# A cross-attention kernel: zeroing and table copies of the setup rounds on GpSimd instead of VectorE

## The edit

GpSimd gets a `prepare_tables(i)` at the end of its round: the four memsets in rounds 0 to 3, the copies to `values` in 4 and 5, to `own_rows` in 6, and the three selection copies, one each, in rounds 9, 10 and 11. The same pieces leave VectorE's `prepare_main`. SyncE issues the load of the selection table at step 8 instead of 9, and waits for three selection copies instead of one signal ahead of the first loads of `x`.

```diff
-                        if n == 9:
+                        if n == 8:
                             sp.wait_ge(s_rawc, 3)
                             sp.dma_start(raw_c[:, 0:QUADS * REG], c_sel.rearrange("p q c -> p (q c)")).then_inc(s_sel, 16)
...
                         if i == 12:
-                            sp.wait_ge(s_selu, 1)
+                            sp.wait_ge(s_selu, 3)
                             load_x((None, 0, 1))
...
                     def prepare_main(i):
-                        n_z = 3 * 2 * QUADS * REG // 4
-                        if i < 4:
-                            nc.vector.memset(space[QD:P, i * n_z:(i + 1) * n_z].bitcast(fp32), 0.0).then_inc(s_zero, 1)
...
-                        if i == 6:
-                            dve.wait_ge(s_ones, 16)
-                            nc.vector.tensor_copy(values[0][:], raw_c[:, 0:VCOLS]).then_inc(s_rawc, 1)
-                        if i == 7:
-                            nc.vector.tensor_copy(values[1][:], raw_c[:, 0:VCOLS]).then_inc(s_rawc, 1)
-                        if i == 8:
-                            nc.vector.tensor_copy(
-                                own_rows[:].rearrange("p t (n c) -> p (t n) c", n=SLOTS),
-                                raw_c[:, 0:VCOLS].rearrange("p (n c) -> p n c", c=SLOT)[:, :, 2:SLOT]).then_inc(s_rawc, 1)
-                        if i == 11:
-                            dve.wait_ge(s_sel, 16)
-                            dve.wait_ge(s_zero, 4)
-                            for n in range(3):
-                                last = nc.vector.tensor_copy(keys[64:P, n, 1, :, :],
-                                                             raw_c[64:P, 0:QUADS * REG].rearrange("p (q c) -> p q c", q=QUADS))
-                            last.then_inc(s_selu, 1)
...
                 def _(pool):
+                    def prepare_tables(i):
+                        n_z = 3 * 2 * QUADS * REG // 4
+                        if i < 4:
+                            nc.gpsimd.memset(space[QD:P, i * n_z:(i + 1) * n_z].bitcast(fp32), 0.0).then_inc(s_zero, 1)
+                        if i == 4:
+                            pool.wait_ge(s_ones, 16)
+                        if i in (4, 5):
+                            nc.gpsimd.tensor_copy(values[i - 4][:], raw_c[:, 0:VCOLS]).then_inc(s_rawc, 1)
+                        if i == 6:
+                            nc.gpsimd.tensor_copy(
+                                own_rows[:].rearrange("p t (n c) -> p (t n) c", n=SLOTS),
+                                raw_c[:, 0:VCOLS].rearrange("p (n c) -> p n c", c=SLOT)[:, :, 2:SLOT]).then_inc(s_rawc, 1)
+                        if i == 9:
+                            pool.wait_ge(s_sel, 16)
+                            pool.wait_ge(s_zero, 4)
+                        if i in (9, 10, 11):
+                            nc.gpsimd.tensor_copy(keys[64:P, i - 9, 1, :, :],
+                                                  raw_c[64:P, 0:QUADS * REG].rearrange("p (q c) -> p q c", q=QUADS)
+                                                  ).then_inc(s_selu, 1)
+
                     for i in range(NI):
...
                         pool.wait_ge(s_kt, i + 1)
                         nc.gpsimd.memset(k_tails[:, CB * i:CB * (i + 1)].rearrange("p b s q k -> p (b s q k)").bitcast(fp32), 0.0
                                          ).then_inc(s_kz, 1)
+                        prepare_tables(i)
```

## The computation

```python
q = _split_heads(x @ w_q, 20)
out_text = _merge_heads(_sdpa(q, _split_heads(text @ w_k, 20), _split_heads(text @ w_v, 20)))
mask_ip = _ip_mask(bbox, ...)          # 0 or -10000 for each row and image token
out_ip = _merge_heads(_sdpa(q, k_ip, v_ip, mask=mask_ip))
out = (out_text + out_ip) @ w_out + b_out + x
```

## The kernel as it stood

| what | value |
|---|---|
| median of the runs | 1208.27 us |
| profiled execution: its time, its span | 1210.46 us, 1208.6 us |
| busy in the span: PE, DVE, ACT, POOL | 94%, 83%, 74%, 71% |
| stretch of the rounds 1 to 15 in the trace | about 59 to 210 us |
| span of a round with none of the work in question | 151.34 to 160.43, 191.40 to 200.70 and 200.70 to 210.00 us: 9.1 to 9.3 us |
| VectorE memsets L1285, 64x3270 | four, 11.1 us in all |
| VectorE copy to own_rows L1299 | 2.3 us |
| GpSimd in a round: context load issues, tail copy 64x520, memset 64x520 | 2.05, 0.66, 0.53 us |
| GpSimd memset L1484, 64x4760, once at 71.38 us | 4.11 us |
| SyncE's queue (SPq) from 151.18 us to about 240 us | issues back to back, but for a wait of 2.2 us for a store of values |
| key load landing and TensorE's max scores after it | DMA keys 235.05 to 237.0 us, then PE ps_m |

### Its profile

The page is one execution under the profiler, slowest core; times in us unless marked ns, Lnnn a source line. Parts: engine busy times, 40 slices in busy tenths (PEclk is TensorE's granted clock), DMA queues, the critical chain, the costliest instruction groups (busy, mean ns, idle before and its releaser), DMA issues.

```text
span 1208.6 us, 34030 instructions
## 1 busy us (share of the span) xinstructions
PE 1141.8 (94%) x12734; PEld 1109.6 (92%) x12734; DVE 999.3 (83%) x1937; ACT 898.3 (74%) x1923; POOL 855.6 (71%) x996
## 2 busy tenths in 40 slices
PE   6999899498988999999999999999999999999995
PEld 5899899388988999999999999999999999999994
DVE  5699987488888888888888888888888888888872
ACT  2344344278877888888888888888888888888882
POOL 0143241067766888888888888888888888888895
PEclk9999999799999999999999999999999999999998
DMA  6299797744454555554555555555555555555431
GB/s 181 62 192 211 143 203 146 130 94 110 95 109 105 116 115 117 126 115 115 117 121 119 122 119 120 123 119 117 116 116 116 118 122 116 115 121 120 111 84 45
DMA packets 341747, 146.93 MB, mean 122 GB/s; under 512 B 280784, under 2 KB 332944, under 8 KB 340304
## 3 DMA queue, kind: packets, MB, share of 16 engines
q1 hardware_dynamic: 338896, 137.40, 51.9%
q0 software_dynamic: 2688, 7.34, 1.8%
HBM read 83.79 MB, written 39.90 MB: 102 GB/s over the span
## 4 chain that ended last, share of the span: by engine, by line
PE 81%; DVE 7%; issue 2%; ACT 2%; SPq 2%; POOL 2%; DMA 0%; POOLq 0%; DVEq 0%; ACTq 0%
PE ps_a L854 16%; PE ps_o L925 12%; PE ps_b L854 11%; PE ps_s L895 9%; PE ps_s L901 9%; PE ps_m L876 9%; PE ps_k L209 4%; PE ps_v L209 2%; PE ps_a L840 2%; PE ps_a L940 2%; DVE k_stage L1192 1%; PE ps_m L883 1%; PE ps_b L841 1%; PE ps_b L941 1%; SPq L635 1%
## 5 line engine op out<-in xcount | busy, mean ns | idle before, releaser
L1505 POOL TENSOR_TENSOR prob_lo<-prob,prob_hi 128x512 f16<-128x512 f32 (+1 forms) x448 | 542.6, 1222 | 152.1 <-ACT prob_hi L1135 152.0
L1134 ACT ACTIVATE prob<-ps_s 128x512 f32<-128x512 f32 (+1 forms) x448 | 257.3, 574 | 38.9 <-PE ps_s L901 34.2
L895 PE MATMUL ps_s<-q_hi_lo,keys 128*128 128x256 f32 x960 | 246.9, 296 | 11.2 <-DMA q_hi_extra<-q_hi_lo 10.1
L1135 ACT ACTIVATE prob_hi<-ps_s 128x512 f16<-128x512 f32 (+1 forms) x448 | 257.0, 574 | 0.0
L901 PE MATMUL ps_s<-q_hi_extra,keys 128*128 128x256 f32 x960 | 234.9, 282 | 0.3 <-ACT q_hi_extra L1088 0.3
L1366 DVE TENSOR_REDUCE stats<-ps_m 128x8 f32<-128x552 f32 x320 | 231.0, 722 | 0.0
L925 PE MATMUL ps_o<-values,prob_hi 128*128 128x68 f16 (+7 forms) x3584 | 200.4, 192 | 1.6 <-DVE heads L1406 1.5
L925 PE MATMUL ps_o<-values,prob_lo 128*128 128x68 f16 (+3 forms) x1792 | 190.4, 192 | 0.0
L925 PEld LDWEIGHTS ps_o<-values,prob_hi 128*128 128x128 f16 x3584 | 174.3, 97 | 13.1 <-issue 1.6
L895 PEld LDWEIGHTS ps_s<-q_hi_lo,keys 128*128 128x128 f32 x960 | 173.4, 191 | 11.9 <-DMA q_hi_extra<-q_hi_lo 10.4
L876 PE MATMUL ps_m<-keys,q_hi_lo 128*128 128x308 f32 x640 | 160.6, 333 | 16.6 <-DVE stats L1366 14.6
(11 more groups left out here) (188 smaller groups left out, 2881.9 us busy)
## 6 DMA issues: line engine op xcount, KB each, us to landing
x_in<-in_x_dram SPq DMA_DIRECT2D x64, 320.0 KB, 3.0
q_hi_extra<-q_hi_lo SPq DMA_DIRECT2D x64, 320.0 KB, 3.3
x_keep<-in_x_dram SPq DMA_DIRECT2D x64, 320.0 KB, 3.5
out_dram<-y SPq DMA_DIRECT2D x128, 160.0 KB, 1.8
k_scratch<-k_stage SPq DMA_DIRECT2D x16, 770.0 KB, 6.0
keys<-k_scratch SPq DMA_DIRECT2D x256, 48.1 KB, 2.2
ctx_in<-in_ctx_dram POOLq DMA_DIRECT2D x56, 128.0 KB, 5.8
keys<-k_scratch SPq DMA_DIRECT2D x256, 24.1 KB, 2.2
```

What stands on the lines that cost most here:

```text
L895: mm(ps, keys[:, n, 0, quad, c:c + P], q_hl[n][:, quad, :], start=i == 0, stop=False)
L1134: nc.scalar.activation(prob[:, s, 0:w], ps_s[(b[1] + s) % 2][:, 0:w], ACT.Exp)
L1135: nc.scalar.activation(prob_hi[par(b)][:, s, 0:w], ps_s[(b[1] + s) % 2][:, 0:w], ACT.Exp).then_inc(s_hi, 1)
L1505: nc.gpsimd.tensor_tensor(prob_lo[par(b)][:, s, 0:w], prob[:, s, 0:w], prob_hi[par(b)][:, s, 0:w], ALU.subtract).then_inc(s_lo, 1)
```

## Forecast, written ahead of the run

VectorE carries most of the sixteen rounds, with TensorE filling some and SyncE's queue releasing the main loop. Gains 2.6 + 1 + 0.5 + 1 = 5.1 us give 1203.2 us, range 1199.5 to 1207.5.

## Timing with the edit

The kernel needs nearly the same time, 0.22% less.

The changed kernel takes 1205.93 us (median of 22 runs, 1201.74 to 1209.93) against 1208.62 us of the kernel before (22 runs): a ratio of 0.9978, 95% interval 0.9968 to 0.9988, or 2.7 us less (1.4 to 3.9). The forecast was 5.1 us less.

The account below looks back on a forecast made before the run.

Parts of the forecast that it names:

- The values copies give 2.6 us in full: Two copies to values, 1.31 and 1.32 us, stand in VectorE's chain in the mask rounds; moving them gives 2.6 us.
- The memsets give 1 us of 1.5: Three memset rounds may each shrink by 0.5 us; DMA engines are already 0.99 busy there, so 1 us counted.
- The own rows give nothing: The own-rows copy, 2.3 us on VectorE, lies in a round that TensorE fills, so its removal counts 0.
- The sum holds nothing for GpSimd beside VectorE: Gains sum to 5.1 us; GpSimd stays under 9 us a round, except round 2, half a microsecond over.
- The selection copies give 0.5 of their 4.24 us: They seem to cost 4.24 us on the chain, but SyncE issues back to back until about 240 us: 0.5 us.
- The earlier load of the selection table gives 1 us: Four value stores behind the load take 9.39 us against 6; a step earlier it falls into SyncE's wait: about 1 us.
- The opposite case, a late ones load: Ones load lands late, GpSimd's context loads wait behind it, rounds lose over 5 us: 1210 us; slower given 0.04.

## Review

### Why the prediction was half right

The direction was right, and the forecast 1203.2 us was 2.7 us too low. The main cause of what was measured: the change wins 2.7 us because the two copies of ones (1.31 and 1.32 us) and the memsets leave VectorE in rounds where VectorE sets the pace. It wins no more because GpSimd's copies then hold up VectorE's own casts in other such rounds, and because taking the 4.24 us of selection copies off VectorE brings nothing measurable: with them put back the kernel took 0.9979 of the time before, against 0.9978. Counted from the first store of keys in the traces: the memsets alone bring the start of the keys of round 6 from 57.13 to 55.56 us, the collisions push it back to 56.96, the value stores of round 8 then begin at 83.32 instead of 85.93 us, and the key load that opens the main loop is issued 3.0 us earlier. The sum is 1.6 - 1.4 + 2.4 + 0.4 = 3.0 us, against 2.7 us by the measured times. The forecast had 1 + 0 + 2.6 + 1.5 = 5.1 us for the same terms. The largest miss is the 1.4 us of the collisions; next is the 1.5 us for the selection copies and their load, of which these two traces show 0.4; and 0.6 us more from the memsets made up for part.

Step by step:

- **The values copies give 2.6 us in full.** Right. The mask rounds fell from about 12 to 10.6 and 11.1 us, and 2.4 us of lead arise there: the stretch from the keys of round 6 to the value stores of round 8 takes 28.80 us in each of three kernels with these copies on VectorE, and 26.36 to 26.62 us in four with them on GpSimd. No run moved these copies alone.
- **The memsets give 1 us of 1.5.** Right in size by the times, somewhat low by the traces, and for a wrong reason. The forecast took a third off because the DMA engines were full. The memset rounds fell from 9.69 to 9.09 us with the DMA engines at 0.99, so those were no brake on the rounds; with the memsets alone moved the kernel was 1.1 us faster (interval 2.9 faster to 0.8 slower), and 1.6 to 1.8 us ahead in the trace.
- **The own rows give nothing.** Nothing is seen to be won where the copy left: from the value stores of round 8 to those of round 9 SyncE's queue takes 10.25 us before and 10.08 after. But this step asked only what the copy costs where it was taken away, not what it does where it was put. There it ran from 109.51 to 111.42 us beside VectorE's split of the output weights and stretched a cast of 0.32 us to 1.82.
- **The sum holds nothing for GpSimd beside VectorE. This is the step that failed.** The prediction checked that GpSimd had room for the copies, not that VectorE could work beside them. The cast that splits the query weights went from 0.65 to 1.82 us, the subtraction behind it from 1.16 to 1.47 and the bias cast from 0.32 to 1.82: 3.0 us on VectorE (the 0.3 of the subtraction came after the copy's end and have no shown cause), 1.4 of them on the path. Doing the own-rows copy three times over made the kernel 3.0 us slower than the change, all of its gain; moving the copies away from the casts brought both casts back to 0.65 and 0.32 us, and the kernel to 4.0 us under before instead of 2.7. The intervals of those two times overlap (2.3 to 5.7 and 1.4 to 3.9); the kernel with the tripled copy and the traces carry the point. The Trainium skill states the rule ("SBUF — State Buffer", section "Who interferes with whom"): VectorE and GpSimd share a pair of SBUF ports; when VectorE runs in a mode that uses both its ports, as casts and copies can, the instruction issued first keeps the shared pair and the other fully blocks, and a VectorE instruction with two SBUF inputs contends with a GpSimd instruction that reads SBUF. The traces agree: two instructions with all operands in SBUF took 4.39 instead of 1.10 us beside three GpSimd copies, while one reading PSUM kept its 0.42 us.
- **The selection copies give 0.5 of their 4.24 us.** Right in kind, and no share is measured: with them put back on VectorE, everything else as changed, the ratio to before is 0.9979 against 0.9978 (intervals of 1.2 us to either side for the change and 2.0 for this kernel). The chain of waits shows them with 4.24 us, but SyncE's queue was issuing back to back from 151.18 us, and from there to the key load that opens the main loop it took 80.04 us before and 79.81 after. The gain turned into a new wait: ScalarE stood 11.3 us for stores of keys, 5.6 us with the copies back on VectorE.
- **The earlier load of the selection table gives 1 us.** Not settled: together with the selection copies it gives 0.4 us between these two traces, but no run moved it alone. From the value stores of round 8 to the key load the four kernels with the early load take 88.7 to 90.0 us and the three with the late one 90.1 to 92.0, so some of the 1 us may be there. The working behind it failed. The prediction took the 9.39 us of the four value stores behind the load for its doing. With the load a step earlier they still took 9.06 us, and the four stores now behind it went from 6.22 to 7.93.
- **The opposite case, a late ones load.** The load did land late: GpSimd waited 5.58 us for it. The context loads came in time all the same. The wait did harm in another way: it put the copy onto VectorE's split of the query weights. In the changed kernel with half of the value stores on GpSimd the same copy ran earlier, at 92.47 us, and the cast took its 0.65 us; but more than the wait had changed there.

### What to carry to other kernels

Work moved from VectorE to GpSimd can cost VectorE as much as it frees if it runs beside VectorE casts, copies and two-input instructions whose operands all lie in SBUF: put it beside those that read PSUM, and look at the durations of the instructions next to it, not only at the room on GpSimd's own timeline. Before an entry in the chain of waits is counted as a gain, look for a queue that issues back to back behind it: here, behind one of DMA issues, 4.24 us less on VectorE made no difference in the time. And when part of an expected gain is missing, look for an instruction that got longer before looking for a new wait: a blocked instruction shows as busy.

### What the runs showed of the hardware

- GpSimd was not far from VectorE at this work, slower by half in the plain cast, even in the memset and quicker in the strided copy: 2.02 us for the 128x2210 cast to f16 (VectorE 1.32), 2.82 us for the 64x3270 memset (VectorE 2.78), 1.91 us for the own-rows copy (VectorE 2.31). The estimate of 3 us for a copy was too high by half.
- A VectorE instruction held up by GpSimd shows as a longer instruction, not as idle time, so VectorE's busy time in the kernel after still holds some 3 us of waiting.
- A value store of 64 rows with 20 runs of 64 bytes has no fixed price on SyncE. Single ones took 0.58 to 5.9 us to issue in the kernel before, the four of a round 6.0 us at best and up to 9.7; these four and what else stands in the queue fill the 9.1 us of a round. With half of the stores taken off this queue, two in a row took from 1.8 us up. GpSimd took 0.9 us for each, every time. That SyncE's longer times are a wait for room in a full queue is an explanation that was not tested. The Trainium skill ("DMA: Bandwidth & Descriptors", section "Issuing engines are not separate DMA queues") has it that issuing from several engines saves only the time of issuing, which it calls usually small; here moving half of the value stores to GpSimd was worth 7.7 us, with their number of packets changed too.
